# Attention phase of a three-phase model kernel: batches every 12 slots in place of 18, and the residual of the recurrence summed on the tensor engine

## The chip, the cores and the metric

The kernel runs on one core of a Trainium2 chip. The metric is the device time of one execution in microseconds (us). Three executions of the kernel before gave a median of 2051.3 us.

## What is computed

The reference is one transformer-like layer on 32 sequences of 128 tokens with 256 features: a token tower (state space blocks and MLPs), then attention, then a mixture of experts. Only the attention is changed:

```
x = layernorm(h)
q, k, v = silu(conv4(x @ Wq.T)), silu(conv4(x @ Wk.T)), silu(conv4(x @ Wv.T))   # causal, depthwise
beta, mix = sigmoid(x @ Wb.T), sigmoid(x @ Wmix.T)
attn = inverse of (I + strict lower part of (beta k) k^T), by chunks of 32 tokens
u_new = attn @ v - (attn @ k_beta) @ S ;  o = q @ S + (q k^T masked) @ u_new ;  S += k^T @ u_new
o = mix * o + (1 - mix) * v ;  o = rmsnorm(o) * norm_w ;  h = h + o @ Wo.T
```

Four heads of 64 features. A sequence has four chunks of 32 tokens, which follow one another in the recurrence. The kernel writes it per sequence without the state S: chunk n of a group is solved as u_n = T_n (v_n - G_n u_earlier), where G holds the products of keys and T_n the inverse triangular block, and the output is (masked q k^T) u. The term in brackets is called the residual here.

## The kernel before, in words

Three phases follow one another with barriers between them: `tower`, `attention`, `experts`. `attention` (from L665) works on 8 groups of 4 sequences, two groups (gi = 0 and 1) to a batch, so 4 batches. Every engine has its program written out by hand from one list of **slots**: `for s in range(FIRST, LAST)`, and in a slot an engine issues what falls into it, in the order of its own list (L878 for GpSimd, L1007 for ScalarE, L1249 for VectorE, L1465 for TensorE). Engines meet only by semaphores; nothing but the order in the lists and these waits sets the schedule. Batch b starts at slot SPAN * b with SPAN = 18, group gi of it HALF = 6 slots later (`group_at`, `batch_at`). FIRST is -5 and LAST 88: 93 slots.

What a batch does, by its own slots (group gi adds 6 in the front part):

- -5, -4: statistics of the group (`stats_of`, `tower_norm`; VectorE L1062 to L1079; GpSimd L788 to L802 makes rstd and nmr). -3: `normed` on ScalarE (L916), turned by TensorE (L1340), split into high part (ScalarE L925) and, at -2, low part (VectorE `tokens_low`, L1084).
- -1 to 5: six projections (TensorE L1349), each one slot ahead of its convolution: first tap on ScalarE (L931), three taps on VectorE (`taps`, L1094), then SiLU on ScalarE (L943) and, for four of the six, a square (L949) whose column sums TensorE makes in the next slot (`sums`, L1369).
- 4, 5: products of keys and queries (TensorE L1387), copied by ScalarE (`g_out`, L971) and masked by VectorE (`kq_out`, L1106), in four pieces that share two PSUM banks, so each piece waits for the copies of the one before.
- 6: v is turned (TensorE `turn_v`, L1398) and scaled (VectorE `v_scaled`, L1117); ScalarE copies the diagonal blocks (`diagonal`, L980). GpSimd's `scales` (slot 5, L816 to L835) comes before it.
- 12 to 17: the inverse for both groups, all on VectorE: `system` (L1124 to L1130), `rows_of` (L1144, L1147), `pairs_of`, `left_of`, `corner_of` (L1154, L1160), `turned` (L1190, L1193).
- 18 + k, k = 0 to 7: the recurrence, four chunks for gi = 0 and then four for gi = 1. TensorE `earlier` (L1410, from the second chunk), VectorE `residual` = v minus that (L1206), TensorE `solved` (L1429, L1431), ScalarE `u_out` (L988), last in its slot.
- 22 and 26: `outputs` (TensorE L1441) and `mixed` (VectorE L1215); then per group `add_v` (L1222), squares (L993), `sum_squares` (L1227, with GpSimd's `out_rstd`, L854 and L857), `scaled` (L1232), `turn_out` (TensorE L1451), `out_high` (ScalarE L998), `out_low` (VectorE L1236) at 26, 27 and 30, 31, and `out_product` (TensorE L1462) with `add_out` (VectorE L1241) at 28, 29 and 32, 33.

In a slot the lists have this order. TensorE: outputs, earlier, first products, projection, turned tokens, sums, gates, solved, second products, turn_v, turn_out and out_product. ScalarE: first g_out, SiLU and square, normed and high part, first tap, gates, sums_out, second g_out, diagonal, out_squares, out_high, u_out. VectorE: mixed, tokens_low, first kq_out, taps, residual, scaled, add_v, second kq_out, v_scaled, out_low and add_out, the inverse, statistics, sum_squares.

Of the kernel before, what the change touches and what calls it, by code (L numbers as in the profile page):

```python
# [23 lines left out]
P = 128  # L24
# [640 lines left out]
def attention(nc, sems, x, ident, half, lnf_sb, wqkv, wbm, wo, conv, norm_w):  # L665
# [14 lines left out]
    SPAN, HALF = 18, 6  # L680
    FIRST, LAST = -5, SPAN * NB + 16
# [11 lines left out]
    with ExitStack() as ctx:  # L693
# [16 lines left out]
        causal = sb("causal", [P, 2, P])  # L710
# [5 lines left out]
        mv = sb("mv2", [P, 2, GT, 2])  # L716
        veps = sb("veps2", [P, 2, GT])
        rstd = sb("rstd2", [P, 2, GT])
        mr = sb("mr", [P, GT])
        nmr = sb("nmr", [P, GT])  # L720
# [4 lines left out]
        sq = sb("sq", [P, 2, GN])  # L725
# [8 lines left out]
        omk = sb("omk", [P, 2, GT, NHD])  # L734
        mixq = sb("mixq", [P, 2, GT, NHD])
        bp = sb("bp", [P, 2 * NQ])
        v = sb("v", [P, 2 * GT, DM])
        g = sb("g2", [P, 2, NQ, P])
        kq = sb("kq", [P, 2, NQ, P])
# [4 lines left out]
        prod = sb("prod", [P, 2048])  # L744
        st_qkv = prod[:, 0:NH2 * 3 * DM].rearrange("p (h c) -> p h c", h=NH2)
        st_wo = prod[:, NH2 * 3 * DM:2048].rearrange("p (h c) -> p h c", h=NH2)
        scm = prod[:, 0:C * C].rearrange("p (i j) -> p i j", j=C)
        xm = sb("xm", [P, 16, 16])
        tt = sb("tt", [P, 2 * NQ, C])
        r = [sb(f"r{n}", [P, NQ, HD]) for n in range(1, NC)]  # L750
        un = [sb(f"u{i}", [P, NQ, HD]) for i in range(2)]
        om = sb("om", [P, 2, GT, DM])
        vm = sb("vm", [P, GT, DM])
        osq = sb("osq", [P, GT, DM])
# [28 lines left out]
        def _(pool):  # L783
            def rstd_of(n):

                ln = n % 2
                pool.wait_ge(S["mv"], n * GT + GT)
                pool.tensor_scalar(veps[:, ln], mv[:, ln, :, 1], EPS, None, ALU.add).then_inc(S["veps"], 1)  # L788
                pool.wait_ge(S["veps"], n + 1)
                if ln == 0:  # L790
                    pool.wait_ge(S["fin2"], n // 2 * GT)
                else:
                    pool.wait_ge(S["hn"], n // 2 * GT)
                pool.tensor_tensor(rstd[:, ln], veps[:, ln], half[:].to_broadcast([P, GT]), ALU.pow).then_inc(S["rstd"], 1)

            def shift_of(m):

                pool.wait_ge(S["rstd"], 2 * m + 2)
                pool.wait_ge(S["hn"], m * GT)
                pool.tensor_tensor(mr[:], mv[:, 1, :, 0], rstd[:, 1], ALU.mult).then_inc(S["mr"], 1)  # L800
                pool.wait_ge(S["mr"], m + 1)
                pool.tensor_scalar(nmr[:], mr[:], -1.0, None, ALU.mult).then_inc(S["nmr"], 1)  # L802
# [7 lines left out]
            def scales(m):  # L810
# [15 lines left out]
                if m >= 2:  # L826
                    pool.wait_ge(S["vm1"], m - 1)
                pool.wait_ge(S["less"], m + 1)
                pool.tensor_tensor(omk[:, gi], less[:], rs_k, ALU.mult).then_inc(S["small"], 1)
                if m >= 2:  # L830
                    pool.wait_ge(S["om1"], 3 * m - 4)
                pool.tensor_tensor(mixq[:, gi], bm[:, :, NHD:2 * NHD], rs_q, ALU.mult).then_inc(S["small"], 1)
# [5 lines left out]
            def v_part(m):  # L838

                gi = m % 2  # L840
                pool.wait_ge(S["v_done"], 2 * m + 2)
                pool.wait_ge(S["small"], SMALL * m + 5)
                pool.wait_ge(S["om1"], 3 * m)
                pool.tensor_tensor(vm[:].rearrange("p t (h d) -> p t h d", h=NHD), v[:, gi * GT:gi * GT + GT, :].rearrange("p t (h d) -> p t h d", h=NHD),
                                   omk[:, gi].unsqueeze(3).to_broadcast([P, GT, NHD, HD]), ALU.mult).then_inc(S["vm1"], 1)

            def clear_u(m):

                pool.wait_ge(S["o_done"], 2 * m + 2)
                pool.memset(un[m % 2][:], 0.0).then_inc(S["u_zero"], 1)  # L850
# [10 lines left out]
            for i in range(2):  # L861
                pool.memset(un[i][:], 0.0).then_inc(S["u_zero"], 1)
# [8 lines left out]
            def masks():  # L871
                pool.affine_select(out=causal[:], in_=causal[:], compare_op=ALU.is_ge, fill=0.0, base=0,
                                   pattern=[[0, 2], [1, P]], channel_multiplier=-1).then_inc(S["masks"], 1)
# [4 lines left out]
            for s in range(FIRST, LAST):  # L878
                if s == 0:
                    masks()  # L880
                for gi in range(2):
                    b = batch_at(s, SPAN + 3 + 4 * gi)
                    if b is not None:
                        v_part(2 * b + gi)
                for gi in range(2):
                    b = batch_at(s, SPAN + 5 + 4 * gi)
                    if b is not None and 2 * b + gi + 2 < NG:
                        clear_u(2 * b + gi)
                m = group_at(s, -5)
                if m is not None:  # L890
                    rstd_of(2 * m)
                m = group_at(s, -4)
                if m is not None:
                    rstd_of(2 * m + 1)
                    shift_of(m)
                for gi in range(2):
                    b = batch_at(s, SPAN + 6 + 4 * gi)
# [11 lines left out]
        def _(act):  # L909
            def normed(m):  # L910
# [4 lines left out]
                for t in range(GT):  # L915
                    act.activation(hn[:, t, :], xt(m, t), ACT.Identity, scale=rstd[:, 1, t:t + 1], bias=nmr[:, t:t + 1]).then_inc(S["hn"], 1)  # L916
# [10 lines left out]
            def first_tap(m, p):  # L927
                n = m * NCH + p
                act.wait_ge(S["qkv_done"], n + 1)
                act.wait_ge(S["silu"], n - 2 if n > 2 else 0)  # L930
# [14 lines left out]
            def square(m, p):  # L945
                n = 4 * m + p
                act.wait_ge(S["silu"], m * NCH + p + 1)
                act.wait_ge(S["ss_mm"], n - 1 if n > 1 else 0)
                act.activation(sq[:, n % 2, :], qkv_t[:, ORDER[p], :], ACT.Square).then_inc(S["sq_done"], 1)  # L949
# [11 lines left out]
            def g_out(m, t):  # L961

                b, gi = divmod(m, 2)
                for e in range(2):
                    j = 2 * t + e
                    act.wait_ge(S["gk_done"], 8 * m + j + 1)
                    if m >= 2:
                        act.wait_ge(S["ps1"], 6 * (m - 1))
                        act.wait_ge(S["gd_done"], 4 * (m - 1))
                    gb = X[e][:].rearrange("p (h c t) -> p h c t", h=2, c=2)  # L970
                    act.activation(g[:, gi, 4 * t + e:4 * t + 4:2, :], gb[:, :, 1, :], ACT.Copy).then_inc(S["g_done"], 1)  # L971

            def diagonal(m):
# [3 lines left out]
                act.wait_ge(S["gcm_done"], b)  # L977
                for n in range(NC):
                    rows = slice(C * n, C * n + C)
                    act.activation(gd[rows, gi * NQ:(gi + 1) * NQ, :], g[rows, gi, :, rows], ACT.Copy).then_inc(S["gd_done"], 1)  # L980

            def u_out(m, n):

                rows = slice(C * n, C * n + C)
                for j in range(2):
                    act.wait_ge(S["ps2"], 8 * m + 2 * n + j + 1)
                    act.wait_ge(S["u_zero"], m + 1 if m else 2)
                    act.activation(un[m % 2][rows, 8 * j:8 * j + 8, :], W[j][rows, :].rearrange("p (q d) -> p q d", q=8), ACT.Copy).then_inc(S["u_done"], 1)  # L988

            def out_squares(m):  # L990
                act.wait_ge(S["om1"], 3 * m + 3)
                act.wait_ge(S["oss"], m)
                act.activation(osq[:], om[:, m % 2], ACT.Square).then_inc(S["osq"], 1)  # L993
# [10 lines left out]
            act.activation(sq[:, 0, 0:4], cw[:, 0, :], ACT.Silu).then_inc(S["table"], 1)  # L1004
            act.wait_ge(S["table"], 1)

            for s in range(FIRST, LAST):  # L1007
# [4 lines left out]
                for p in range(NCH):  # L1012
                    m = group_at(s, p)
                    if m is not None:
                        gate_out(m, p)
                        if p < 4:
                            square(m, p)
                m = group_at(s, -3)
# [20 lines left out]
                for gi in range(2):  # L1039
                    b = batch_at(s, SPAN + 5 + 4 * gi)  # L1040
                    if b is not None:
                        out_squares(2 * b + gi)
                    for h in range(2):
                        b = batch_at(s, SPAN + 8 + 4 * gi + h)
                        if b is not None:
                            out_high(2 * b + gi, h)
                for k in range(2 * NC):
                    b = batch_at(s, SPAN + k)
# [5 lines left out]
        def _(dve):  # L1054
            def stats_of(n):
# [13 lines left out]
                for t in range(GT):  # L1069
                    dve.bn_aggr(mv[:, ln, t, :], stats[:, t, :]).then_inc(S["mv"], 1)  # L1070

            def tower_norm(m):

                dve.wait_ge(S["rstd"], 2 * m + 1)
                for t in range(GT):
                    dve.scalar_tensor_tensor(xt(m, t), xt(m, t), mv[:, 0, t, 0:1], lnf_sb[:, 0, :], ALU.subtract, ALU.mult).then_inc(S["fin1"], 1)
                for t in range(GT):
                    dve.wait_ge(S["fin1"], m * GT + t + 1)
                    dve.scalar_tensor_tensor(xt(m, t), xt(m, t), rstd[:, 0, t:t + 1], lnf_sb[:, 1, :], ALU.mult, ALU.add).then_inc(S["fin2"], 1)  # L1079
# [1113 lines left out]
```

## Time and profile before

| quantity | value |
|---|---|
| three executions | 2051.81, 2051.3, 2044.88 us |
| the profiled execution | 2051.84 us, its span 2050.0 us |
| TensorE matmul busy | 1604.8 us (78%), mean granted clock 0.852 |
| VectorE busy | 1269.2 us (62%) |
| ScalarE busy | 865.4 us (42%) |
| GpSimd busy | 571.2 us (28%) |
| attention, first to last instruction | 1039.7 to 1750.3 us of the span |

The span runs from the first to the last instruction. An engine's busy time is the union of its instructions; TensorE's clock is granted at 0.5 or 1.0 of 2.4 GHz, and a stretch's figure is the mean of the two levels. Below, a number in square brackets behind a row of the timeline is the time for which the engine had stood idle before it, with the instruction that ended the wait.

### The profile page before, as it was taken

What the parts mean: (1) busy time and instruction counts of PE and PEld (TensorE: products, weight loads), DVE (VectorE), ACT (ScalarE), POOL (GpSimd) and SP (SyncE); (2) the same over time, 40 slices, a digit from 0 to 9 for tenths busy, and PEclk for the clock granted to TensorE, in tenths of its full rate; (3) what the DMA queues carried; (4) which work ended last, traced back from release to release, by engine and by line L of the source; (5) the groups of instructions that cost most, each with busy time, mean ns of one, the idle gap of its engine ahead of it and who ended that gap; (6) DMA issues with size and microseconds to landing.
All of it is one profiled execution on the core that took longest, in us unless ns stands there. A gap on an engine that the chain in (4) does not pass through costs nothing. (4 is left out here: it accounts for less than half of the span.)

```text
span 2050.0 us, 34035 instructions
## 1 busy us (share of the span) xinstructions
PE 1604.8 (78%) x11108; PEld 1438.1 (70%) x11108; DVE 1269.2 (62%) x2834; ACT 865.4 (42%) x1508; POOL 571.2 (28%) x635
## 2 busy tenths in 40 slices
PE   2699999999999999999957378368548737545991
PEld 2598898898889888889845277357447637545990
DVE  4466676666766667666445855684774674564775
ACT  2255556545655555555434223223313402433550
POOL 5422213222322222222121212211302301574551
PEclk9799999999999999999977568667857957557996
DMA  5200001000010000000000000000000000535558
GB/s 132 73 1 0 0 11 42 0 0 0 11 42 0 0 0 1 1 0 0 1 22 1 0 1 1 1 1 1 1 0 1 1 1 1 169 110 143 157 150 269
DMA packets 54934, 68.97 MB, mean 34 GB/s; under 512 B 10240, under 2 KB 47872, under 8 KB 54816
## 3 DMA queue, kind: packets, MB, share of 16 engines
q1 hardware_dynamic: 45216, 43.25, 7.0%
q0 software_dynamic: 8448, 23.15, 3.7%
q8 instruction: 67, 1.10, 0.2%
q10 hardware_dynamic: 1152, 1.06, 0.2%
q14 instruction: 51, 0.42, 0.1%
HBM read 42.05 MB, written 25.38 MB: 33 GB/s over the span
## 5 line engine op out<-in xcount | busy, mean ns | idle before, releaser
L599 PEld LDWEIGHTS ACC<-w_w,g_w 128*128 128x128 f32 x3072 | 389.3, 188 | 46.1 <-DVE g_w L457 19.0
L599 PE MATMUL ACC<-w_w,g_w 128*128 128x256 f32 x3072 | 405.4, 282 | 16.1 <-DVE g_w L457 15.7
L585 PE MATMUL MID<-h,w_w 128*128 128x512 f32 x1536 | 404.8, 398 | 11.1 <-DVE h L386 11.1
L311 ACT ACTIVATE g_w<-MID,col 128x512 fp32r<-128x512 f32 x256 | 176.4, 689 | 386.8 <-PE MID L585 379.8
L457 DVE TENSOR_TENSOR g_w<-gfull,g_w 128x512 fp32r<-128x512 f32 x256 | 179.7, 702 | 240.1 <-ACT gfull L312 239.9
L585 PEld LDWEIGHTS MID<-h,w_w 128*128 128x128 f32 x1536 | 270.9, 189 | 59.5 <-DVE h L386 11.9
L192 POOL TENSOR_SCALAR veps<-mv 128x4 f32<-128x4 f32 x64 | 25.4, 397 | 664.0 <-DVE mv L374 664.0
L312 ACT ACTIVATE gfull<-MID,col 128x512 f32<-128x512 f32 x256 | 174.5, 682 | 0.0
L206 POOL TENSOR_TENSOR x<-x,b_bc (+2 forms) x128 | 132.5, 1064 | 55.1 <-DVE hn L380 55.1
L386 DVE TENSOR_TENSOR h<-full,h 128x512 fp32r<-128x512 f32 x128 | 101.4, 792 | 54.7 <-ACT full L262 51.8
L1349 PE MATMUL bk<-a_w,qkv_w 128*128 128x512 f32 x288 | 100.8, 498 | 30.0 <-DVE a_w L1084 25.1
L261 ACT ACTIVATE h<-TR,col 128x512 fp32r<-128x512 f32 x128 | 100.0, 781 | 54.7 <-PE TR L545 45.0
L1094 DVE SCALAR_TENSOR_TENSOR cv<-bk,cw,cv 128x508 f32<-128x508 f32 x144 | 106.4, 739 | 21.1 <-ACT cv L931 17.5
L567 PE MATMUL UY<-d_w,h 128*128 128x256 f32 x768 | 114.9, 286 | 0.0
L380 DVE TENSOR_SCALAR hn<-x,mv,rstd 128x256 f32 (+1 forms) x256 | 88.6, 409 | 35.2 <-POOL rstd L194 35.2
L567 PEld LDWEIGHTS UY<-d_w,h 128*128 128x128 f32 x768 | 103.3, 195 | 0.0
L1349 PEld LDWEIGHTS bk<-a_w,qkv_w 128*128 128x128 f32 x288 | 64.4, 239 | 53.3 <-DVE a_w L1084 24.4
L262 ACT ACTIVATE full<-TR,col 128x512 f32<-128x512 f32 x128 | 100.3, 783 | 0.0
L1340 PE MATMUL bk<-ident,hn 128*128 128x128 f32 x64 | 15.4, 422 | 107.7 <-ACT hn L916 107.7
L1742 POOL DMA_INDIRECT slot_out<-y,dest_i x80 | 76.8, 960 | 73.9 <-ACT y L1813 61.1
L545 PE MATMUL TR<-ident,hn 128*128 128x128 f32 x512 | 68.1, 277 | 33.8 <-DVE hn L380 33.8
L368 DVE BATCH_NORM_STATS2 stats<-x 128x6 f32 (+1 forms) x256 | 89.7, 413 | 6.1 <-DVE x L452 5.1
(241 smaller groups left out, 2919.0 us busy)
## 6 DMA issues: line engine op xcount, KB each, us to landing
xs<-slots SPq DMA_DIRECT2D x80, 129.0 KB, 2.2
st_w<-w SPq DMA_DIRECT2D x8, 1024.0 KB, 8.0
ys<-slot_out SPq DMA_DIRECT2D x16, 512.0 KB, 6.7
gu_w<-wgu SPq DMA_DIRECT2D x16, 256.0 KB, 4.1
out<-x SPq DMA_DIRECT2D x8, 512.0 KB, 7.4
dn_w<-wd SPq DMA_DIRECT2D x16, 128.0 KB, 4.4
slot_out<-y,dest_i POOLq DMA_INDIRECT x80, 2.6
slots<-pad SPq DMA_DIRECT2D x9, 129.0 KB
```

The lines of the kernel that those rows point to most:

```text
L206: pool.tensor_tensor(xx, xx, b2_l, ALU.add).then_inc(b2_done, 1)
L261: act.activation(dst[:, HI, h, :], TR[h][:], ACT.Identity, scale=sc, bias=bi).then_inc(evac_done, 1)
L262: act.activation(full[:, h, :], TR[h][:], ACT.Identity, scale=sc, bias=bi).then_inc(evac_done, 1)
L311: act.activation(g_w[:, m, HI, :], MID[m][:], ACT.Gelu, bias=column(l, 8 + f)).then_inc(gelu_done, 1)
L312: act.activation(gfull[:, m, :], MID[m][:], ACT.Gelu, bias=column(l, 8 + f)).then_inc(gelu_done, 1)
L386: dve.tensor_tensor(dst[:, LO, h, :], full[:, h, :], dst[:, HI, h, :].bitcast(F32), ALU.subtract)\
L457: dve.tensor_tensor(g_w[:, m, LO, :], gfull[:, m, :], g_w[:, m, HI, :].bitcast(F32), ALU.subtract)\
L567: last_mm = pe.matmul(o, h1[:, a, h, tok], d_w[:, b, h, :], start=False, stop=(i == 5))
L585: last = pe.matmul(MID[m][:], w1_w[:, a, h, fs], h2[par][:, b, h, :], start=(i == 0), stop=(i == 5))
L599: last = pe.matmul(o, g_w[:, m, a, tok], w2_w[:, b, f, :], start=(f == 0 and i == 0 and t % 2 == 0), stop=(f == NF - 1 and i == 2), skip_g ...
L1094: dve.scalar_tensor_tensor(dst[:, :, k:P], src[:, :, 0:P - k], cw[:, c, 3 - k:4 - k], dst[:, :, k:P], ALU.mult, ALU.add)\
L1349: last = pe.matmul(CONV[p % 2][:], qkv_w[:, a, h, c * P:(c + 1) * P], a_w[m % 2][:, b, h, :], start=(i == 0), stop=(i == 5))
```

## The change

**Slots.** SPAN is 12, and the recurrence and what follows it start LAG = 18 slots after the batch's start, as before. FIRST is -6 and LAST 70: 76 slots. Three batches are now in work at a time. Statistics of both groups come at -6, -5 (gi = 0) and -4, -3 (gi = 1) of the batch. In the steady part the slots repeat every 12. Besides one projection, one set of taps and one SiLU in every slot, they hold:

| slot mod 12 | front and inverse | recurrence and output of earlier batches |
|---|---|---|
| 0 | v_scaled and diagonal (gi 1), system | chunk 2 of gi 1, sum_squares (gi 0) |
| 1 | rows_of | chunk 3 of gi 1, scaled (gi 0) |
| 2 | pairs_of | outputs (gi 1), out_low (gi 0) |
| 3 | left_of, normed (gi 1) | add_v (gi 1), out_low (gi 0) |
| 4 | tokens_low (gi 1), products (gi 0), corner_of | out_product (gi 0), sum_squares (gi 1) |
| 5 | products (gi 0), turned | out_product (gi 0), scaled (gi 1) |
| 6 | v_scaled and diagonal (gi 0), statistics | chunk 0 of gi 0, out_low (gi 1) |
| 7 | statistics and tower_norm | chunk 1 of gi 0, out_low (gi 1) |
| 8 | statistics | chunk 2 of gi 0, out_product (gi 1) |
| 9 | normed (next batch, gi 0), statistics and tower_norm | chunk 3 of gi 0, out_product (gi 1) |
| 10 | tokens_low (next batch, gi 0), products (gi 1) | outputs (gi 0), chunk 0 of gi 1 |
| 11 | products (gi 1) | chunk 1 of gi 1, add_v (gi 0) |

**Residual.** `residual` on VectorE is gone. `g_out` copies with scale -1, `earlier` first adds identity times v (one matmul of 512 columns for each of its two halves) into the bank and then the products with -G, and ScalarE copies the sum (`r_out`, after SiLU and square in its slot).

**Buffers.** v, g, kq, omk and mixq are rings of three groups in place of two; there is one u buffer, cleared after each group's outputs, in place of two; squares go into cv, squares of the output into vm, and the staging of the weights and the scratch of the inverse into other tiles. `left_of` and `corner_of` make their largest products in two halves each.

```
-    SPAN, HALF = 18, 6
-    FIRST, LAST = -5, SPAN * NB + 16
+    SPAN, HALF, LAG, RING = 12, 6, 18, 3
+    FIRST, LAST = -6, SPAN * (NB - 1) + LAG + 16
...
-            act.activation(g[:, gi, 4 * t + e:4 * t + 4:2, :], gb[:, :, 1, :], ACT.Copy).then_inc(S["g_done"], 1)
+            act.activation(g[:, gi, 4 * t + e:4 * t + 4:2, :], gb[:, :, 1, :], ACT.Copy, scale=-1.0).then_inc(S["g_done"], 1)
...
+            def r_out(m, n):
+                rows = slice(C * n, C * n + C)
+                act.wait_ge(S["rest_zero"], n)
+                if m >= 1:
+                    act.wait_ge(S["ps2"], 8 * (m - 1) + 2 * n + 2)
+                for j in range(2):
+                    act.wait_ge(S["ps1"], 6 * m + 2 * (n - 1) + j + 1)
+                    act.activation(r[n - 1][rows, 8 * j:8 * j + 8, :], W[j][rows, :].rearrange("p (q d) -> p q d", q=8), ACT.Copy).then_inc(S["r_done"], 1)
...
+                pe.matmul(W[j][rows, :], ident[:, rows], v[:, gi * GT + 2 * j:gi * GT + 2 * j + 2, :], start=True, stop=False, skip_group_check=True)
                 for q in range(8 * j, 8 * j + 8):
-                    last = pe.matmul(W[j][rows, (q % 8) * HD:(q % 8 + 1) * HD], g[:, gi, q, rows], un[m % 2][:, q, :], start=True, stop=True)
+                    last = pe.matmul(W[j][rows, (q % 8) * HD:(q % 8 + 1) * HD], g[:, gi, q, rows], un[:, q, :], start=False, stop=True, skip_group_check=True)
...
-            product(xm[:, :, 0:8], acm[:, 16:32, 0:16], tcm[:, 0:16, 0:8], r1)
+            for e in range(2):
+                half_i = slice(8 * e, 8 * e + 8)
+                product(xm[:, half_i, 0:8], acm[:, 16 + 8 * e:24 + 8 * e, 0:16], tcm[:, 0:16, 0:8], r1 + 2 * e)
...
-            dve.tensor_tensor(r[n - 1][rows, q8, :], vq[rows, q8, :], W[j][rows, :].rearrange("p (q d) -> p q d", q=8), ALU.subtract)
...
-                m = group_at(s, -5)
-                if m is not None:
-                    stats_of(2 * m)
-                m = group_at(s, -4)
-                if m is not None:
-                    tower_norm(m)
-                    stats_of(2 * m + 1)
                 for gi in range(2):
+                    b = batch_at(s, -6 + 2 * gi)
+                    if b is not None:
+                        stats_of(2 * (2 * b + gi))
+                    b = batch_at(s, -5 + 2 * gi)
+                    if b is not None:
+                        tower_norm(2 * b + gi)
+                        stats_of(2 * (2 * b + gi) + 1)
...
-                    b = batch_at(s, SPAN + 8 + 4 * gi + h)
+                    b = batch_at(s, LAG + 8 + 4 * gi + h)
```

## Rows read from the trace of the kernel before

**Rows 1.** Busy time by stretches: length, then PE, PEld, DVE, ACT, POOL, clock, DMA.

```profile
1039.70:1065.50 25.80, 5.60 (x23) 4.66 (x23) 10.54 (x29) 7.55 (x12) 12.26 (x18) 0.54 0.15 42
1065.50:1186.80 121.30, 66.56 (x303) 52.60 (x304) 85.01 (x144) 36.56 (x72) 25.16 (x30) 0.64 0.00 1
1186.80:1357.60 170.80, 112.61 (x856) 98.78 (x856) 108.33 (x173) 49.94 (x94) 33.93 (x38) 0.72 0.00 1
1357.60:1525.80 168.20, 109.29 (x856) 95.71 (x856) 108.67 (x174) 49.95 (x94) 33.93 (x38) 0.73 0.00 1
1525.80:1680.70 154.90, 100.20 (x812) 87.69 (x812) 100.99 (x148) 46.00 (x87) 32.80 (x33) 0.74 0.00 1
1680.70:1750.30 69.60, 54.74 (x576) 51.10 (x576) 25.54 (x31) 14.06 (x22) 8.06 (x5) 0.74 0.00 1
1357.60:1473.10 115.50, 90.85 (x784) 79.83 (x784) 64.98 (x110) 45.31 (x86) 30.94 (x32) 0.83 0.00 1
1473.10:1525.80 52.70, 18.44 (x72) 15.88 (x72) 43.69 (x65) 4.64 (x8) 2.99 (x6) 0.53 0.00 0
```

**Rows 2.** Groups of instructions by line and form, 1357.6 to 1525.8: count, busy, mean ns, idle before.

```profile
L1349 PE MATMUL bk<-a_w,qkv_w 128*128 128x512 f32 x72 | 23.7, 472 | 11.4 <-DVE a_w L1084 11.1 <-DVE cv L1094 0.3
...
L988 ACT ACTIVATE u<-bk 32x512 f32<-32x512 f32 x16 | 8.9, 582 | 6.5 <-PE bk L1431 6.4
...
L1206 DVE TENSOR_TENSOR r<-v,bk 32x512 f32<-32x512 f32 x12 | 8.0, 685 | 1.7 <-PE bk L1410 1.3
...
L1106 DVE TENSOR_TENSOR kq<-bk,causal 128x256 f32<-128x256 f32 x16 | 6.0, 419 | 15.5 <-ACT g L971 15.5
...
L1236 DVE SCALAR_TENSOR_TENSOR ow<-bk,nw,ow 128x512 fp32r<-128x512 f32 x4 | 3.0, 746 | 4.0 <-ACT ow L998 4.0
...
L1215 DVE TENSOR_TENSOR om<-bk,mixq 128x512 f32<-128x512 f32 x4 | 2.8, 692 | 17.4 <-PE bk L1441 17.4
...
L1241 DVE TENSOR_TENSOR x<-x,bk 128x512 f32<-128x512 f32 x4 | 2.7, 675 | 8.1 <-PE bk L1462 8.1
L1117 DVE TENSOR_TENSOR v<-bk,inv 128x512 f32<-128x512 f32 x4 | 2.6, 686 | 8.4 <-POOL inv L824 4.9 <-PE bk L1398 3.5
```

**Rows 3.** Timeline of slots 14 and 15 of the same step on VectorE.

```profile
1489.52 1.67 DVE L1076 SCALAR_TENSOR_TENSOR x<-x,mv,lnf_sb 128x256 f32<-128x256 f32 x4
...
1494.24 0.38 DVE L1070 BATCH_NORM_AGGREGATE mv<-stats 128x2 f32<-128x6 f32 x4
...
1503.30 3.67 DVE L1154 TENSOR_TENSOR prod<-acm,tcm 128x2048 f32<-128x2048 f32 x1
...
1509.32 1.89 DVE L1154 TENSOR_TENSOR prod<-acm,tcm 128x1024 f32<-128x1024 f32 x1
```

**Rows 4.** Timeline of slot 6: recurrence step to v scaled.

```profile
1423.70 1.98 PE L1410 MATMUL bk<-u,g 128*32 128x64 f32 x32 [2.30 <-ACT u L988]
...
1429.90 1.29 DVE L1117 TENSOR_TENSOR v<-bk,inv 128x512 f32<-128x512 f32 x2 [3.50 <-PE bk L1398]
```

**Rows 5.** Timeline of slot 8: square to out_low.

```profile
1444.80 0.63 ACT L949 ACTIVATE sq<-qkv_t 128x512 f32<-128x512 f32 x1
...
1446.76 0.75 DVE L1236 SCALAR_TENSOR_TENSOR ow<-bk,nw,ow 128x512 fp32r<-128x512 f32 x1 [2.65 <-ACT ow L998]
```

**Rows 6.** Timeline of slots 3 to 6: taps, turned tokens, outputs, first products, taps of slot 6.

```profile
1377.59 2.30 DVE L1094 SCALAR_TENSOR_TENSOR cv<-bk,cw,cv 128x508 f32<-128x508 f32 x3
...
1383.23 1.97 PE L1340 MATMUL bk<-ident,hn 128*128 128x128 f32 x8 [3.89 <-ACT hn L916]
...
1390.17 7.09 PE L1441 MATMUL bk<-u,kq 128*128 128x64 f32 x32
...
1399.33 2.08 PE L1387 MATMUL bk<-qkv_t 64*128 64x256 f32 x8 [2.07 <-DVE a_w L1084]
...
1422.52 2.29 DVE L1094 SCALAR_TENSOR_TENSOR cv<-bk,cw,cv 128x508 f32<-128x508 f32 x3
```

**Rows 7.** Timeline of the last stretch: the first `earlier` with nothing beside it.

```profile
1684.36 3.62 PE L1410 MATMUL bk<-u,g 128*32 128x64 f32 x32
```

More of the change, by code:

```diff
@@ L860, in _ @@
                 pool.memset(r[n - 1][:], 0.0).then_inc(S["rest_zero"], 1)
-            for i in range(2):
-                pool.memset(un[i][:], 0.0).then_inc(S["u_zero"], 1)
+            pool.memset(un[:], 0.0).then_inc(S["u_zero"], 1)
             pool.memset(heads[:], 0.0).then_inc(S["masks"], 1)
@@ L929, in first_tap @@
                 act.wait_ge(S["qkv_done"], n + 1)
-                act.wait_ge(S["silu"], n - 2 if n > 2 else 0)
+                if n >= 3:
+                    act.wait_ge(S["silu"], n - 2)
+                    old, op = divmod(n - 3, NCH)
+                    if op < 4:
+                        act.wait_ge(S["ss_mm"], 4 * old + op + 1)
                 act.activation(cv[:, n % 3, :], CONV[p % 2][:], ACT.Copy, scale=cw[:, ORDER[p], 3:4]).then_inc(S["tap0"], 1)
@@ L1017, in _ @@
                             square(m, p)
+                for k in range(2 * NC):
+                    b = batch_at(s, LAG + k)
+                    if b is not None and k % NC:
+                        r_out(2 * b + k // NC, k % NC)
                 m = group_at(s, -3)
@@ L1268, in _ @@
                         taps(m, p)
-                for k in range(2 * NC):
-                    b = batch_at(s, SPAN + k)
-                    if b is not None and k % NC:
-                        residual(2 * b + k // NC, k % NC)
                 for gi in range(2):
-                    b = batch_at(s, SPAN + 7 + 4 * gi)
+                    b = batch_at(s, LAG + 7 + 4 * gi)
                     if b is not None:
                         scaled(2 * b + gi)
-                    b = batch_at(s, SPAN + 5 + 4 * gi)
+                    b = batch_at(s, LAG + 5 + 4 * gi)
                     if b is not None:
@@ L1368, in sums @@
                     at = 32 + (p // 2 * GT + t) * NHD + p % 2 * 2
-                    last = pe.matmul(SM[:, at:at + 2], sq[:, n % 2, t * P:(t + 1) * P], heads[:], start=True, stop=True)
+                    last = pe.matmul(SM[:, at:at + 2], cv[:, n % 3, t * P:(t + 1) * P], heads[:], start=True, stop=True)
                 last.then_inc(S["ss_mm"], 1)
@@ L1440, in outputs @@
                     for q in range(8 * j, 8 * j + 8):
-                        last = pe.matmul(W[j][:, (q % 8) * HD:(q % 8 + 1) * HD], kq[:, gi, q, :], un[m % 2][:, q, :], start=True, stop=True)
+                        last = pe.matmul(W[j][:, (q % 8) * HD:(q % 8 + 1) * HD], kq[:, gi, q, :], un[:, q, :], start=True, stop=True)
                     last.then_inc(S["o_done"], 1)
```

229 lines of the change are left out of this document (112 added, 117 removed).

## The prediction

> **What bounds the kernel now.** I read the busy time by stretches first. Only the attention changes: its six stretches from 1039.7 to 1750.3 us last 25.8 + 121.3 + 170.8 + 168.2 + 154.9 + 69.6 = 710.6 us of a span of 2050.0, and the rest is taken as it is [rows 1]. The reader is to see that no engine is full in a batch step of 18 slots: VectorE is busy for 108.7 of 168.2 us, TensorE for 109.3, at a mean clock of 0.73, ScalarE for 50. The step has two parts: twelve slots of 115.5 us, in which TensorE works 90.9 and VectorE 65.0, and six slots of 52.7 us, the inverse, in which VectorE works 43.7 and TensorE 18.4 at clock 0.53. The change lays the second part over the first half of the next batch's first part. So the question is whether VectorE's idle 168.2 - 108.7 = 59.5 us a step shrinks. The groups by line say what ends it [rows 2]: outputs 17.4, the copies ahead of the masked products 15.5, v 8.4, the output product 8.1, the high part of the output 4.0, the residual 1.7. These are waits within one slot, from engine to engine and back, and an engine that issues in order can't fill them with work that stands behind them in its list. That is why I follow the new lists slot by slot and don't divide by slots: 76 slots in place of 93 would give 581 us.
>
> **The change part by part.** *Residual.* VectorE loses 12 instructions of 685 ns a step, 8.0 us busy, and their 1.7 of waits. ScalarE gains 12 copies of the same shape as u's, 12 x 0.58 = 7.0 us, to 57; it has room for them, but they stand behind SiLU and square, 1.3 us later after the taps than the subtraction stood. TensorE gains two matmuls of 512 columns for each `earlier`. Their price isn't in the trace. From below: the projection's matmuls of 512 columns take 472 ns in the mean, and in half as many instructions for a matmul as this type needs, so two cost at least 0.9. From above: the sixteen of one `earlier` carry the same 1024 columns in the same type in 1.98 us [rows 4], 3.62 at the low clock [rows 7], and with less of it for start-up the new ones can't cost more. I take 2.0, since type and tile shape are the same: 12 us of TensorE a step. The Trainium skill (FP8 and Floating Point Precision, TensorE Precision Notes) says that true FP32 takes four passes through the array; an estimate from that and 2.4 GHz is 1.7 us for two, which would shorten the end below by 2 us and change nothing else.
>
> *Inverse.* It loses nothing. A product of 2048 elements at 3.67 becomes two of 1024 at 1.89 [rows 3], twice, so 0.3 us more with the reductions. VectorE's busy time a step is then 108.7 - 8.0 + 0.3 = 101 us, with some 4 of gaps between its dependent instructions 105: the floor of a step of 12 slots.
>
> *Waits of VectorE in the new slots* (TensorE at the high clock unless said; 0 is a multiple of 12). Slot 0: v is scaled only behind `earlier`, projection, `solved` and turn_v. That took 1431.2 - 1423.7 = 7.5 in slot 6 before [rows 4], with identity 9.5; the taps and v's own time aside, 6.4 idle. Slot 1: 1.1 for GpSimd's root. Slot 2: 0.6 for the outputs, and 2.5 for the high part, as 2.65 before [rows 5]. Slot 3: out_low stands ahead of left_of and needs SiLU and square 1.2, normed 2.1, tokens turned 2.0 and the sums 1.8 (low clock), turn_out 1.1 and the high part 0.8: 9 after the taps, less add_v, so 7.8 idle. This wait is new. Slots 4 and 5: copies of products 5.1, output product 1.8, small ones 1, so 7.9; the rest of the old waits lies behind corner_of. Slot 6: 1.8 for v and 1.5 for the high part. Slots 7 to 9 are where the second group's output now meets the recurrence and the statistics: taps, SiLU, square, residual's copy, `solved` (2.0), output product (1.7), add_out, statistics, and only then the next taps. It idles 5.7, 4.9 and, with normed and turned tokens between, 10.2. The statistics' 5.1 (1489.5 to 1494.6 [rows 3]) stands in that chain twice, 1.8 twice. Slots 10 and 11: from the first products to the next slot's taps, as slots 4 to 6 before, 1422.5 - 1399.3 = 23.2 [rows 6]; with 2.0 for the identity, less 2.8 for the high clock, 22.4, of which 13.7 idle. Together 6.4 + 1.1 + 3.1 + 7.8 + 7.9 + 3.3 + 5.7 + 4.9 + 10.2 + 13.7 = 64.1. A step of 12 slots: 105 + 64 = **169 us**, against 168.2 for 18. The inverse does cover waits, but the moved output chain and normed in slots 3, 7, 8 and 9 make as many.
>
> *The whole stage.* Start: 25.8 + 1.5, the second group's statistics now ahead of the first low part, which itself waits for weights: 27.3. Slots 0 to 17: before 121.3. Now slots 12 to 17 hold six taps 13.8, masked products and a low part 4.3, their waits 5.3, and lose 6.9 of statistics, +16.5; slots 6 to 11 gain the next batch's 13.8 of statistics, three fifths of it in what was idle, and a turning of tokens, +11; slots 0 to 5 lose 3: 146. Slots 18 to 23, the step's second half without an output chain: 66 (slots 6 to 8 22, slots 9 and 10 to the products 21, then the 23). Slots 24 to 35: 169. Slots 36 to 47, with no next batch in its second half: 169 less 13.8 of statistics and 1.2 of the low part: 154. Slots 48 to 53: inverse 35, the recurrence's passes 12, v 1.3, waits 13: 61.5. The end, slots 54 to 69: 69.6 + 6 x 2.0 for the identity, which nothing hides, + 2 where the clock is low, + 2.5 for a high part ahead of u twice: 86. Sum: 27.3 + 146 + 66 + 169 + 154 + 61.5 + 86 = 709.8, against 710.6. Between the idle gaps of slots 8 and 9 TensorE may fall to the low clock; for half of such a fall in three steps I add 4. The profiled execution took 2051.84 us, 0.5 above the median of 2051.3: 2051.8 - 0.8 + 4 = **2055**. Cover: the single u buffer's clearing (GpSimd) lies behind `solved` of the next group, and the rings of three have a slot to spare; neither costs anything as long as a slot lasts over 3 us.
>
> **The rivals.** *A, the inverse is a real cover.* If the waits in slots 3 and 7 to 9 are half of what I follow (the high part is ready earlier, add_out finds its product), a step takes some 140: two steps save 58, the others 10: 1987. For it: VectorE's 59.5 idle is wide, and GpSimd and ScalarE are under half busy. Against: every list is in order.
>
> *B, TensorE keeps its high clock.* In the twelve slots with TensorE at 90.9 of 115.5 busy the clock is 0.83, in the six of the inverse 0.53. Laid over each other, TensorE has 109.3 + 12 to do in each 169. If it then stays high, the low-clock terms of slots 3 to 6 go, 8 us a step over 3.3 steps, and the 4 above: 2055 - 26 - 4 = 2025. The Trainium skill (TensorE: Matmul & The Clock Gate, What's actually happening) says that the throttled state is the default and activity releases it; by that rule the denser lists speak for B. Here 109.3 of 168.2 busy came with 0.73.
>
> *C, slower: the clock falls in slots 8 to 11.* After 3.9 us of idle TensorE turned tokens in 1.97 and took 7.09 for the outputs [rows 6], a low clock through 20 us of dense work. The new slots 8 and 9 have gaps of 3 and 4 us, and there `solved`, the output product, turned tokens and sums stand in VectorE's chain. All of them low cost 9 a step, in 3.3 steps 30, of which 4 are counted: 2055 + 26 = 2081. It decides once such a gap lasts as long as the one in the row.
>
> **How the numbers follow.** The forecast 0.41 (its own range 2040 to 2070, from errors of 2% in followed chains), A 0.12, B 0.22, C 0.25. 0.5% of 2051.3 is 10 us, about what a measurement of this kernel can tell from no change: 2041 and 2062. Faster: A, 0.20 of B and 0.04 of the forecast, 0.36. Slower: 0.23 of C and 0.12 of the forecast, 0.35. Same: 0.29. The range leaves out A and the far half of what is beyond B and C: 2010 to 2088.
>
> **What would show it.** Right: stretches of 12 slots of 160 to 178 us between two transposes into tt; VectorE busy 101 in them; add_out idle behind the output product 13 to 16 a step and out_low behind the high part over 12, against 8.1 and 4.0; `r_out` 0.58 each; `earlier` near 4.0. B shows as a clock over 0.85 in the step, A as a step under 150 with VectorE over 0.7 busy, C as a clock of 0.5 from the turned tokens of slot 9 on. A time beyond 2010 or 2088 would make the followed chain wrong.

## The result and the profile after

| | before | after |
|---|---|---|
| median of 4 executions | 2051.56 us | 2074.32 us (2067.89 to 2084.43) |
| ratio | | 1.0116, 95% interval 1.0083 to 1.0148 |
| the profiled execution, its span | 2051.84, 2050.0 | 2067.89, 2066.1 |
| attention, first to last instruction | 710.6 us | 730.1 us |

The kernel is slower by 1.2%, 23 us. The profiled execution is the fastest of its four, 6 us under their median. Its attention is 19.5 us longer than before and its span only 16.1, since its tower ended 6 us earlier (attention starts at 1033.7 in place of 1039.7) and its experts took 2.6 us longer. Busy time by the stretches that the prediction named, in the profile after (columns as in [rows 1]):

```profile
1033.70:1060.80 27.10, 5.62 (x20) 4.70 (x20) 17.15 (x53) 7.55 (x12) 14.23 (x23) 0.52 0.15 40
1060.80:1209.20 148.40, 97.61 (x438) 77.74 (x438) 102.13 (x176) 51.73 (x104) 27.21 (x39) 0.70 0.00 1
1209.20:1276.20 67.00, 59.00 (x502) 47.00 (x502) 34.30 (x83) 29.03 (x55) 15.86 (x23) 0.83 0.00 1
1276.20:1455.30 179.10, 119.65 (x880) 95.60 (x880) 100.91 (x167) 56.52 (x107) 33.81 (x38) 0.75 0.00 1
1455.30:1617.00 161.70, 108.33 (x843) 86.19 (x844) 86.93 (x116) 54.02 (x102) 27.93 (x26) 0.78 0.00 1
1617.00:1681.00 64.00, 24.91 (x208) 19.88 (x208) 48.64 (x52) 9.92 (x16) 10.82 (x7) 0.64 0.00 0
1681.00:1763.80 82.80, 65.01 (x632) 52.72 (x632) 20.32 (x23) 22.14 (x36) 9.01 (x6) 0.85 0.00 1
```

| stretch | forecast | measured |
|---|---|---|
| start | 27.3 | 27.1 |
| slots 0 to 17 | 146 | 148.4 |
| slots 18 to 23 | 66 | 67.0 |
| slots 24 to 35, the full step | 169 | 179.1 |
| slots 36 to 47 | 154 | 161.7 |
| slots 48 to 53 | 61.5 | 64.0 |
| the end | 86 | 82.8 |

The full step is the one to look at. VectorE is busy for 100.9 us of it, the forecast's 101, so the 10 us too many are all waiting. The step's groups by line and form name the waits (columns as in [rows 2]; 1276.2 to 1455.3 of the profile after):

```profile
L1127 DVE TENSOR_TENSOR kq<-bk,causal 128x256 f32<-128x256 f32 x17 | 6.4, 419 | 24.1 <-ACT g L976 24.1
...
L1248 DVE SCALAR_TENSOR_TENSOR ow<-bk,nw,ow 128x512 fp32r<-128x512 f32 x4 | 3.0, 750 | 20.5 <-ACT ow L1014 20.5
L1253 DVE TENSOR_TENSOR x<-x,bk 128x512 f32<-128x512 f32 x4 | 2.7, 685 | 20.4 <-PE bk L1471 20.4
L1139 DVE TENSOR_TENSOR v<-bk,inv 128x512 f32<-128x512 f32 x4 | 2.7, 689 | 9.1 <-PE bk L1406 9.1
```

The low part of the output (L1248) idles VectorE for 20.5 us where it was 4.0 before, and add_out (L1253) for 20.4 where it was 8.1 [rows 2]: the output chain is the new waiter, as forecast, and with 20.4 against 13 to 16 a longer one than forecast. The masked products (L1127) wait 24.1 where it was 15.5. These are the engine groups of the residual's new home in the same step:

```profile
L1004 ACT ACTIVATE r<-bk 32x512 f32<-32x512 f32 x12 | 6.6, 583 | 2.3 <-PE bk L1419 2.2
L1417 PE MATMUL bk<-v,ident 128*32 128x512 f32 x24 | 15.7, 744 | 9.2 <-ACT u L994 9.2
```

ScalarE's copies last 0.58 each, as forecast. Identity keeps TensorE busy for 15.7 us a step, not 12: of its instructions some take 0.59 and some 1.06 us, the two clock levels. At the high clock one `earlier` looks like this (timeline of the profile after, slot 1 of a step):

```profile
1288.03 1.04 PE L1417 MATMUL bk<-v,ident 128*32 128x512 f32 x2 [1.01 <-ACT u L994]
1288.91 1.06 PE L1419 MATMUL bk<-u,g 128*32 128x64 f32 x16
1289.81 1.02 PE L1417 MATMUL bk<-v,ident 128*32 128x512 f32 x2
1290.67 1.06 PE L1419 MATMUL bk<-u,g 128*32 128x64 f32 x16
```

It lasts from 1288.03 to 1291.73, 3.7 us, against 1.98 before [rows 4]: identity costs 1.7, where I took 2.0. That is the estimate that I had worked out from the four passes of true FP32 in the Trainium skill (FP8 and Floating Point Precision, TensorE Precision Notes), and the trace agrees with it.

Where in the step the 10 us lie, the starts of the taps tell, which stand once in each slot. Slots 0 to 5 took 90.4 us, and the chain behind the prediction's idle terms, with VectorE's work between them, gives 91.9. Slots 6 to 11 took 88.7 and the chain gives 77.5. Busy time of slots 6, 7, 8, 9, and 10 with 11, in the profile after:

```profile
1366.60:1376.40 9.80, 6.24 (x48) 4.42 (x49) 5.89 (x15) 5.93 (x11) 2.21 (x6) 0.63 0.00 0
1376.40:1391.90 15.50, 14.11 (x127) 10.59 (x125) 7.84 (x23) 4.86 (x8) 1.27 (x2) 0.90 0.00 1
1391.90:1403.70 11.80, 8.55 (x73) 7.01 (x73) 4.51 (x15) 4.19 (x7) 2.07 (x6) 0.86 0.01 2
1403.70:1430.30 26.60, 17.85 (x126) 15.80 (x125) 10.81 (x27) 8.02 (x15) 5.74 (x8) 0.75 0.00 1
1430.30:1455.30 25.00, 22.27 (x167) 17.14 (x165) 7.73 (x15) 7.03 (x16) 6.72 (x7) 0.72 0.00 1
```

The chain gives 10, 13.9, 10.3, 23.7 and 19.6 for them. In slot 7 TensorE is busy for 14.1 of 15.5 us, and in slots 10 and 11 for 22.3 of 25.0: there TensorE is nearly full, and VectorE, busy for a third to a half, is not. The chain had taken 2.8 us off slots 10 and 11 for a high clock. It mostly did not come: the products of keys and queries still take 2.08, as in [rows 6], until the third of them runs at the high clock in 1.14 (timeline of the profile after):

```profile
1427.18 2.08 PE L1395 MATMUL bk<-qkv_t 64*128 64x256 f32 x8 [4.75 <-DVE a_w L1105]
...
1434.13 2.08 PE L1395 MATMUL bk<-qkv_t 64*128 64x256 f32 x8
...
1442.67 1.14 PE L1395 MATMUL bk<-qkv_t 64*128 64x256 f32 x8
```

Slots 8 and 9 show what rival C named (timeline of the profile after):

```profile
1395.50 1.07 ACT L1004 ACTIVATE r<-bk 32x512 f32<-32x512 f32 x2
1396.14 3.39 PE L1440 MATMUL bk<-r,tt 128*32 128x64 f32 x32 [3.25 <-ACT r L1004]
1399.46 1.85 PE L1471 MATMUL bk<-wo_w,ow 128*128 128x256 f32 x12
1401.35 0.69 DVE L1253 TENSOR_TENSOR x<-x,bk 128x512 f32<-128x512 f32 x1 [7.19 <-PE bk L1471]
...
1410.52 1.97 PE L1348 MATMUL bk<-ident,hn 128*128 128x128 f32 x8 [4.01 <-ACT hn L918]
1413.92 3.39 PE L1440 MATMUL bk<-r,tt 128*32 128x64 f32 x32
1418.95 0.69 DVE L1253 TENSOR_TENSOR x<-x,bk 128x512 f32<-128x512 f32 x1 [13.01 <-PE bk L1471]
```

After 3.25 and 4.01 us of idle `solved` (L1440) takes 3.39, against 1.98 at the high clock (in the run filled, below), and turned tokens 1.97. VectorE waits for add_out behind them, 7.19 and 13.01 us.

So three causes were open: identity's length on TensorE, the place of the residual's copy on ScalarE, and the clock in slots 8 and 9; and beside them the output chain, whose place in VectorE's list is not forced.

### The profile page after: what moved, and what is told of

It is laid out like the page before. It is cut to its first block and busy times, and to the rows that moved or that the text cites. A ratio compares the mean times of both kernels' runs of the same rounds, so it can differ in the third digit from the quotient of the medians.

```text
span 2066.1 us, 34200 instructions
## 1 busy us (share of the span) xinstructions
PE 1635.8 (79%) x11204; PEld 1430.0 (69%) x11204; DVE 1240.7 (60%) x2802; ACT 891.6 (43%) x1556; POOL 561.4 (27%) x635
## 3 DMA queue, kind: packets, MB, share of 16 engines
q10 hardware_dynamic: 1152, 1.06, 0.2%
## 5 line engine op out<-in xcount | busy, mean ns | idle before, releaser
L599 PEld LDWEIGHTS ACC<-w_w,g_w 128*128 128x128 f32 x3072 | 388.1, 188 | 42.2 <-DVE g_w L457 16.1
L192 POOL TENSOR_SCALAR veps<-mv 128x4 f32<-128x4 f32 x64 | 24.1, 377 | 660.5 <-DVE mv L374 660.5
L949 ACT ACTIVATE qkv_t<-cv 128x512 f32<-128x512 f32 x48 | 30.2, 630 | 201.1 <-DVE cv L1115 201.1
L1395 PE MATMUL bk<-qkv_t 64*128 64x256 f32 x256 | 52.2, 542 | 57.3 <-DVE a_w L1105 35.6
```

Of the source, the lines that this page charges most:

```text
L599: last = pe.matmul(o, g_w[:, m, a, tok], w2_w[:, b, f, :], start=(f == 0 and i == 0 and t % 2 == 0), stop=(f == NF - 1 and i == 2), skip_g ...
```

## The experiments

Each ratio is against the kernel before on the same chip (its medians there 2050.2 to 2052.9), so a difference between two runs' medians can be off by some 3 us. "Attention" is from the first statistics to the last add_out of the profiled execution. It is free of what the tower varies, but not exact either: slots 0 to 17, where no recurrence runs yet, take 148.4 in after and 153.1 in slots_alone and identity_copy_dve.

**The two parts, each alone.** residual_alone is the kernel before with the residual part only (18 slots, its rings and u buffers); slots_alone is the kernel after with the subtraction back on VectorE (and G unsigned again, its products no longer added onto identity):

```
                 pe.wait_ge(S["u_done"], 8 * m + 2 * (n - 1) + j + 1)
-                pe.matmul(W[j][rows, :], ident[:, rows], v[:, ...], start=True, stop=False, ...)
...
-                act.activation(r[n - 1][rows, ...], W[j][rows, :]..., ACT.Copy).then_inc(S["r_done"], 1)
+                dve.tensor_tensor(r[n - 1][rows, q8, :], vq[rows, q8, :], W[j][rows, :]..., ALU.subtract).then_inc(S["r_done"], 1)
```

> The kernel before, batches 18 slots apart, with only the residual moved (identity times v on the tensor engine, g negated, the copy by ScalarE). Theory (the lists are in order, and a slot's engines wait for each other in turn): TensorE gets 1.7 to 2.0 us more in each of six slots a step, and the copy stands 1.3 us later behind SiLU and square; the end gets 10 to 12 us longer, the steps 4 to 8 each: 2051 + 11 + 18 = 2080 (2068 to 2090). Rival (VectorE's 8 us a step are what counts): 2051 + 11 - 20 = 2042.

> The changed kernel, batches 12 slots apart, with the residual back on VectorE and no identity matmul. Theory: the end shrinks by 10 to 12, the steps by 4 to 8 each, so about 2074 - 11 - 15 = 2048 (2040 to 2060): the slots alone are worth nothing. Rival (the closer batches are a gain of some 25 that the residual hides): 2025. Rival (closer batches are what costs): 2070 or more.

Measured: residual_alone 2068.96 us, ratio 1.0075 (1.0048 to 1.0101). slots_alone 2046.47, ratio 0.9978 (0.9957 to 0.9999). So the residual costs 19 us by itself at 18 slots and 28 at 12 (2074.3 less 2046.5), and the 12 slots are worth 4, with an interval that nearly reaches none. The full step of slots_alone (busy time by windows) is 8 us shorter than that of after:

```profile
1276.20:1447.30 171.10, 113.34 (x856) 98.96 (x856) 108.77 (x178) 49.83 (x95) 33.81 (x38) 0.73 0.00 1
```

VectorE has 7.9 us more to do in it and yet it is shorter. And its TensorE is as slow in slots 8 and 9 as that of after (timeline of slots_alone):

```profile
1393.75 3.58 PE L1443 MATMUL bk<-r,tt 128*32 128x64 f32 x32 [3.73 <-DVE r L1218]
...
1409.81 3.62 PE L1443 MATMUL bk<-r,tt 128*32 128x64 f32 x32
```

So the low clock there comes with the 12 slots even without the change of the residual, and is not what parts after from slots_alone.

**Identity or the copy.** identity_copy_dve keeps identity on TensorE and lets VectorE copy the sum, where it subtracted before; copy_first is the kernel after with `r_out` ahead of SiLU and square in ScalarE's list:

```
-                act.activation(r[n - 1][rows, 8 * j:8 * j + 8, :], ..., ACT.Copy).then_inc(S["r_done"], 1)
+                dve.tensor_copy(r[n - 1][rows, q8, :], ...).then_inc(S["r_done"], 1)
```

> The changed kernel with identity times v kept on TensorE, and the copy of the sum made by VectorE in the place where the subtraction stood. It splits the residual's cost, 2074 - 2046 = 28. Theory: the identity matmuls stand in the end with 10 and in slots 11 and 0 of a step, 16 to 18 in all, and the copy behind SiLU 10: 2063. Rival (it is all the copy's place): 2048. Rival (it is all TensorE): 2074.

> The changed kernel with ScalarE's copy of the residual ahead of SiLU and square in its slot. Theory: solved starts 3.3 us earlier in slot 8 and 2.5 in slot 1, and the output product with it: 3 to 5 us less in a step, 10 to 13 in all: 2062. Rival (SiLU is what is late, and now stands behind a copy that waits for TensorE): 2075 to 2085.

Measured: identity_copy_dve 2072.88 us, ratio 1.0092 (1.0069 to 1.0115), hardly different from after. Against slots_alone its attention is 731.8 to 709.6, 22 us longer, and the median 26. So the split that I expected between identity and the copy's place fell: identity alone, with the copy where the subtraction stood, costs nearly as much as the whole change of the residual. copy_first took 2064.53, ratio 1.006 (1.0044 to 1.0077), 10 us less than after. The copy's place behind SiLU and square has a price of its own then, of about the size of what VectorE's freed 8 us a step bring back.

Over the whole time the two cancel, but not in the full step. It lasts 173.8 in identity_copy_dve and 170.6 in copy_first, against 171.1 in slots_alone and 179.1 in after (busy time by windows, identity_copy_dve and then copy_first):

```profile
1283.40:1457.20 173.80, 116.28 (x880) 92.22 (x880) 108.83 (x179) 49.69 (x95) 33.82 (x38) 0.76 0.00 1
1276.90:1447.50 170.60, 114.79 (x880) 90.93 (x880) 100.88 (x166) 56.41 (x107) 33.82 (x38) 0.78 0.00 1
```

The second half of the step by its slots, from the starts of the taps (the forecast's column is for after):

| slots | forecast | slots_alone | identity_copy_dve | copy_first | after |
|---|---|---|---|---|---|
| 6 | 10 | 9.8 | 9.8 | 9.8 | 9.8 |
| 7 | 13.9 | 13.7 | 15.6 | 15.6 | 15.5 |
| 8 | 10.3 | 10.6 | 9.0 | 6.9 | 11.8 |
| 9 | 23.7 | 25.6 | 25.6 | 24.1 | 26.7 |
| 10 and 11 | 19.6 | 20.4 | 23.6 | 23.7 | 24.9 |
| sum | 77.5 | 80.1 | 83.6 | 80.1 | 88.7 |

With identity in the list, slot 7 and slots 10 and 11 are longer wherever the copy stands, by 1.8 and 3.2. The copy's place costs 4.9 in slot 8, 2.6 in slot 9 and 1.2 in slots 10 and 11. In copy_first `solved` of slot 8 no longer waits for the taps, SiLU and square: it runs behind other work at the high clock, and add_out waits 2.30 in place of 7.19 (timeline of copy_first):

```profile
1393.75 1.98 PE L1440 MATMUL bk<-r,tt 128*32 128x64 f32 x32
...
1397.38 0.69 DVE L1253 TENSOR_TENSOR x<-x,bk 128x512 f32<-128x512 f32 x1 [2.30 <-PE bk L1471]
```

So the 8 us that the residual adds to the full step go with the copy's place (170.6 to 179.1), as far as one profiled execution of each can tell. What identity costs lies mostly outside it: identity_copy_dve is longer than slots_alone by 4 us in slots 18 to 23, by 2.7 in the full step, and by 15 from slot 36 to the end.

**Is it the length of identity?** identity_twice issues each identity matmul twice; the second overwrites the first.

```
                 pe.matmul(W[j][rows, :], ident[:, rows], v[:, ...], start=True, stop=False, ...)
+                pe.matmul(W[j][rows, :], ident[:, rows], v[:, ...], start=True, stop=False, ...)
```

> After, with the identity matmuls of every earlier issued twice (the second overwrites the first, so the result is the same). 24 earliers times 1.7 us add 41 us of TensorE work. Theory (the identity's cost is TensorE's own time on the path, about two thirds of it exposed, as 26 of 41 were between identity_copy_dve and slots_alone): 24 to 30 us more than after, 2098 to 2104. Rival (the 26 came from what the identity waits for, v and the bank, or from the sum being started later, not from its length): under 10 us more, below 2084.

Measured: 2111.78 us, ratio 1.0302 (1.0271 to 1.0332), 37 more than after. Over the attention TensorE is busy for 528.8 us in place of 480.1, 48.7 more, and the attention lasts 770.2 in place of 730.1, 40 more. These are the windows over the whole attention, of identity_twice:

```profile
1039.10:1809.30 770.20, 528.75 (x3616) 393.45 (x3616) 410.33 (x663) 231.28 (x429) 139.10 (x162) 0.74 0.01 2
```

The length decides, more than I expected (2098 to 2104): four fifths of what is added to `earlier` is added to the time. Here too the full step takes little of it, 184.4 against 179.1; most lies in the other stretches. Identity stands in the chain of the recurrence (u copied, `earlier`, residual, `solved`, u copied), which runs in eight of the twelve slots, and what stands behind it in TensorE's list waits for it.

**The clock.** filled gives TensorE six identity matmuls on unused columns ahead of turned tokens and `solved` in slots 7, 8 and 9, in the idle time before them:

```
+                for k in (1, 2, 3):
+                    b = batch_at(s, LAG + k)
+                    if b is not None and b + 1 < NB:
+                        for i in range(6):
+                            pe.matmul(SM[:, 128:256], ident[:], ident[:], start=True, stop=True)
```

> The changed kernel with six matmuls of identity times identity (128 columns, into unused columns of the bank of the sums; no output depends on them) in slots 7, 8 and 9, where TensorE stands idle 3 to 4 us ahead of solved or of the turned tokens. If the low clock there is what made the step 10 us longer than forecast: solved 3.4 falls to 2.0, turned tokens 1.97 to 1.1, outputs stay at the high clock, 3 to 8 us less a step: 2060 to 2068. If not: the same or up to 5 us more, 2074 to 2080.

Measured: 2088.36 us, ratio 1.0173 (1.015 to 1.0196), 14 more than after. Slots 8 and 9 in its timeline:

```profile
1406.00 1.98 PE L1440 MATMUL bk<-r,tt 128*32 128x64 f32 x32 [1.90 <-ACT r L1004]
...
1418.80 1.94 PE L1348 MATMUL bk<-ident,hn 128*128 128x128 f32 x8 [2.67 <-ACT hn L918]
...
1422.17 3.62 PE L1440 MATMUL bk<-r,tt 128*32 128x64 f32 x32
```

In slot 8 the filling holds the clock: `solved` takes 1.98 and the slot 10.2 in place of 11.8. In slot 9 it doesn't: behind 2.67 us of idle the turned tokens are slow again, and `solved` takes 3.62. By the rule that throttled is the default and activity releases it (the Trainium skill, TensorE: Matmul & The Clock Gate, What's actually happening) the first was to be expected. The time is above both of my expectations. The filling stands in the same list as the real work: slot 7, where TensorE was nearly full, grows from 15.5 to 17.0 us. What a low clock costs in after is not settled by this run; in slot 8, with the filling in it, holding the clock gave 1.6.

**The output's place in VectorE's list.** output_last is the kernel after with out_low and add_out moved behind the inverse and the statistics; output_behind_inverse moves them behind the inverse alone; before_output_last is the kernel before with the first of these orders:

```
-                for gi in range(2):
-                    for h in range(2):
-                        ... out_low(2 * b + gi, h)
-                    for j in range(2):
-                        ... add_out(2 * b + gi, j)
                 b = batch_at(s, 12)
...
                         stats_of(2 * (2 * b + gi) + 1)
+                for gi in range(2):
+                    for h in range(2):
+                        ... out_low(2 * b + gi, h)
+                    for j in range(2):
+                        ... add_out(2 * b + gi, j)
```

> The changed kernel with VectorE's out_low and add_out issued behind the inverse and the statistics of their slot, nothing else. Theory: the waits of out_low (7.4 in slot 3, 2.7 in slot 2, 7.5 in slot 7) and of add_out (7.2 and 13.0 in slots 8 and 9) are covered by left_of, pairs_of and 12 us of statistics: 20 us less in a step, some 45 in all: 2030 (2015 to 2045). Rival (VectorE's waits are set by TensorE's low clock or by the recurrence, and come back at the next wait): 2065 to 2075.

> The kernel before with the same new order of VectorE's list. Theory: of its 8.1 us of waits for the output product and 4.0 for the high part a step, 10 are covered: 2051 - 25 = 2026 if nothing else is late, 2035 to 2045 if the next slot takes half back. Rival: no change, 2051.

> The changed kernel with out_low and add_out behind the inverse of their slot but still ahead of the statistics. It splits the 29 us that the new order of the list gave. Theory: slots 2 and 3 (2.7 and 7.4 us of waits for the high part) are covered, slots 7 to 9 are not; 10 us less in slots 24 to 29 and 36 to 41, some 14 in all with what is given back: 2060. Rival (the statistics' cover is all of it): 2074. Rival (it is all in slots 2 and 3): 2045.

Measured: output_last 2045.11 us, ratio 0.9974 (0.9956 to 0.9992), 29 less than after, where I expected some 45; output_behind_inverse 2053.14, ratio 0.9999 (0.9974 to 1.0025), so 21 of the 29 are the inverse no longer standing behind the output part, and 8 the statistics. The same order gives the kernel before 11 us (2038.76, ratio 0.993, 0.9905 to 0.9956). The full step and its two waits in output_last:

```profile
1281.40:1442.00 160.60, 119.51 (x880) 96.19 (x880) 101.29 (x167) 56.64 (x107) 33.92 (x38) 0.78 0.00 1
```

```profile
L1248 DVE SCALAR_TENSOR_TENSOR ow<-bk,nw,ow 128x512 fp32r<-128x512 f32 x4 | 3.0, 743 | 5.3 <-ACT ow L1014 5.3
L1253 DVE TENSOR_TENSOR x<-x,bk 128x512 f32<-128x512 f32 x4 | 2.7, 682 | 12.1 <-PE bk L1471 12.1
```

out_low's wait falls from 20.5 to 5.3 and add_out's from 20.4 to 12.1; VectorE's work is the same. The step is 18.5 shorter: of the 23.5 taken off these two waits the masked products took 4.7 back (28.8 in place of 24.1). The new wait in front of left_of that the prediction named was real, and it was a matter of order.

**Towards a faster kernel.** slots_output_last is slots_alone with the output part last. tokens_earlier is that with normed, turned tokens and their high and low parts one slot earlier (-4, -4, -3 in place of -3, -3, -2), so that slots 3 and 9 no longer hold statistics, normed and turned tokens one behind the other:

```
-                m = group_at(s, -3)
+                m = group_at(s, -4)
                 if m is not None:
                     turn_tokens(m)
```

tokens_earlier_identity is tokens_earlier with the change's residual.

> Batches 12 slots apart, residual back on VectorE, and out_low and add_out behind the inverse and the statistics. Theory (the two repairs are separate waits): 2050 - 4 - 29 = 2017 (2008 to 2026), faster than both kernels. Rival (they cover the same waits): 2040 to 2046.

> The 2012 us version (slots 12 apart, residual on VectorE, output last) with normed, the turning of the tokens, and their high and low parts one slot earlier. Theory: in slot 10 the first products no longer wait behind outputs, mixed and tokens_low, and in slot 4 they run beside left_of: 5 and 3 us less in a step, 20 in all: 1992 (1985 to 2002). Rival (the turned tokens only push the recurrence of slots 8 and 2): 2012 to 2018.

> tokens_earlier with the change's residual (identity on TensorE, copy on ScalarE). slots_output_last with the residual was output_last: 2012 against 2045, 33 us dearer. Theory (the residual's cost is the same wherever the lists are tight): 1993 + 28 to 33, 2021 to 2026. Rival (with the waits ahead of normed and turned tokens gone, TensorE's identity is hidden beside VectorE): 1993 + 10 or less, below 2003.

| kernel | us | ratio (95%) | attention |
|---|---|---|---|
| slots_output_last | 2012.0 | 0.9784 (0.9756 to 0.9811) | 673.6 |
| tokens_earlier | 1992.95 | 0.971 (0.9651 to 0.9768) | 650.2 |
| tokens_earlier_identity | 2028.85 | 0.9895 (0.9865 to 0.9925) | 687.2 |

tokens_earlier is the fastest, 60 us (2.9%) under the kernel before on its chip. It leaves the change's residual out. Its full step, from one start of the taps to that twelve slots on, lasts 139 us, with VectorE's waits ahead of the masked products at 9.9 in about that stretch, in place of 24.1. Two more things follow. With the order mended 12 slots beat 18 by 27 us (2012.0 against 2038.8), where with the old order they were worth 4. And the price of the residual grows as the lists tighten: 19 us at 18 slots, 28 at 12, 33 with the output part last (2045.1 less 2012.0), 36 with tokens earlier. Counted from the kernel before on each run's own chip they are 19, 26, 36 and 38. So the denser schedule doesn't hide identity, which in all is 41 us of TensorE's time (24 times 1.7). That it is the fewer waits left to lie in which let more of it show is my reading; no run tests it.

## Why the prediction was off by 19 us

The time, 2074.3, is inside the range (2010 to 2088) and on the side that had 0.35. The forecast's own 2055 is 19 too low, and outside its own range (2040 to 2070): the wide range holds the time because it was drawn to hold rival C too. Nor did the chances call a direction, with 0.36 for faster against 0.35 for slower.

- **The step that failed is the chain of slots 6 to 11, with the residual and the clock in it.** It gave 77.5 us and they took 88.7, in three places. Slot 7: the chain has no identity in it, as I took `earlier` to lie beside the taps. On the chip `solved` and the transposes of the output stand behind it in TensorE's list, and it lasts 6.1 us there (1374.51 to 1380.57, in part at the low clock) against 3.62 in slots_alone; the slot took 15.5 in place of 13.9. Slots 8 and 9: the copy behind SiLU and square was in the chain, but with `solved` at 2.0. It took 3.39 both times, and the slots 38.5 in place of 34.0; copy_first shows 31.0 with the copy in front. Slots 10 and 11: identity was in it with 2.0, and 2.8 was taken off for a high clock. Identity added 3.2 (20.4 to 23.6), the high clock mostly did not come, and they took 24.9 in place of 19.6.
- **The residual's balance** came out with it. I took 9.7 us a step off VectorE (8.0 and 1.7), put 4.0 of identity on the path, and in slots 7 to 9 put the copy 1.3 later: some 2 us less a step. On the chip the change of the residual adds 8 (179.1 less 171.1).
- **The waits of slots 0 to 5 held:** 90.4 against 91.9, with the 7.8 of slot 3 among them (7.39 measured at 1327.0, L1248).
- **The slots' gain in cover was judged rightly for this order:** slots_alone took 171.1 a step and 2046.5 in all, 4 below the kernel before, so the inverse covers hardly more than the output chain newly uncovers. What the prediction treated as fixed, the output part ahead of the inverse, was a large part of what kept rival A away: with the output part last, the tokens a slot earlier and the subtraction on VectorE the step is 139 us and the time 1993, near A's 140 and 1987. That this is near A's numbers is chance, since A was priced with identity; with it the same order takes 2028.9.
- **Rival B** fell as a forecast: the clock over the step is 0.75, not over 0.85. Yet there is something to it. Over the whole attention the clock is 0.71 before, 0.70 in slots_alone and 0.75 after.
- **Rival C** gave 2081 and was nearest in time. Its sign, a low clock in slots 8 and 9, is there, though in parts: `solved` and turned tokens are low, but the outputs at 1418.75 take 3.68, half of the 7.09 of before [rows 6]. But the same low clock is in slots_alone, which took 2046.5. So a part of C belongs in the step of 171. In slots 8 and 9 C isn't what makes after slower than slots_alone, but it is 2.8 of what the forecast missed there (twice 3.39 less 2.0).
- **The end** was over-priced, 86 against 82.8: at 1.7 identity's six would be 10.2 in place of 12, and the 2 for a low clock did not fall due (0.85 there). The profiles agree only roughly on identity's price here: the same stretch takes 78 in slots_alone and 89 in identity_copy_dve.
- Over the stage the misses are 10 for the full step, 8 for slots 36 to 47, 2 to 3 each for slots 0 to 17 and 48 to 53, and -3 at the end. They come to 20, the 730.1 against 709.8. Against that stand the 4 us that the forecast held for a falling clock and 3 us by which the rest of the profiled execution was shorter than before; the median is 6 above that execution, which leaves the 19.
- **The signs:** VectorE's 101 us, out_low's wait over 12, `r_out` at 0.58 and `earlier` near 4.0 (3.7) were there. Add_out's 20.4 was not 13 to 16, and the stretch of slots 30 to 41, between two transposes into tt, took 180.9 and not 160 to 178.

## What to carry to other kernels

Work taken off one engine is only free on the next where that one is off the chain: a matmul that adds v by identity stood in the recurrence, which runs in eight of twelve slots, and nine tenths of a repeated one's cost (37 of 41 us at the high clock's price) was seen in the time. Where a copy stands in an in-order list counts as much: behind SiLU and square it cost 10 us, and in one full step all that the residual's change cost there. When iterations are laid closer together, look again at the order inside each engine's list: what waits for other engines goes behind what doesn't, and here that, not the overlap as such, made the difference between 4 and 27 us.

## What the hardware showed beyond what I expected

Adding TensorE work raised the granted clock: 0.70 over the attention in slots_alone, 0.74 to 0.75 with identity, and 24 identities of at least 1.7 us added only 17 us of busy time (480.1 less 463.1), as other matmuls ran faster (the mean clock says so; no run separates them). It didn't pay: the time still rose by 28. And a low clock can be held off in one slot by filler (1.98 for `solved`) and be there in the next behind 2.67 us of idle.
